# The prologue of a graph-attention kernel in another order: loads, biases, statistics, terms and mask

## The chip, the cores and the metric

The kernel runs on all eight NeuronCores of one Trainium2 chip. Each core computes two of the sixteen batch items by itself and nothing is exchanged. The metric is the device time in microseconds (us) of the slowest core; the engines of a core (PE, DVE, ACT, POOL, SP) are those of the profile.

## The reference, cut to what matters

```
h = relu((x - mean) / sqrt(var + 1e-5))        # layer norm over the 512 features
q, k, v = h Wq + bq, h Wk + bk, h Wv + bv      # 16 heads of 32
scores = q k^T / sqrt(32); scores = -inf where adj == 0
attn = softmax(scores); out = x + (attn v) Wo + bo
```

x and adj are (16, 512, 512), adj as int32 (0 or 1); the four weights are 512x512 float32, 1 MB each.

## The kernel before, in words

A batch item on a core is four row tiles of 128 (`T`) and four chunks of 128 features (`C`); the 16 heads go in four groups of four (`G`, `HG`). Every float32 operand of a projection is split into a high part and a rest (`w_hi`/`w_lo`, `h_hi`/`h_lo`), and a projection is three products per chunk: hi by hi, hi by lo, lo by hi, so twelve matmuls (`project`, L930; `do_work`, L940). Before a group's scores can go through the exponential, the largest masked score of every query must be known: `maximum` (L981 on PE, L762 on DVE) computes q k^T once more into one of three banks and reduces it under the mask, 16 products for a group. Their sixteen columns (`top`) are turned by PE (item "m"), split (`top_hi`, `top_lo`) and written as two more rows beside q in `stacks`, a layout in which a head's parts lie below one another, filled by DMAs: twelve to a group and its q and k (`stack`, L387), two for the maxima.

The loop over groups computes the scores of one group, the maxima of the next and the projections of the one after. What the first group needs stands ahead of it as the **prologue**, a list of items (L69) that each engine walks in its own instruction order:

- "h" (four): DVE computes statistics (`layernorm_stats`) and normalises a tile in `x_sb` (`layernorm_apply`, L743), PE turns it (L961), ACT writes `h_hi` (L594), DVE `h_lo` (L783). The reciprocal deviation is a power on POOL (L535, L537).
- "q", "k": the projections of heads 0 to 3 into `parts`, then of heads 4 to 7 into `attn_hi`; ACT evacuates the high part with the bias (L591), DVE the rest (L779). `stack` follows on SP when the second has been split.
- "b" (four): PE turns the mask (L966), ACT writes `mask_k` (L611). The mask itself, `mask_q`, is made by DVE from the int32 adj tiles in `res` (`convert_mask`, L753, four instructions).
- "w", "w", "v", "v": the value projections of four tiles, into `v_sb` (L602). Within the first three, the 16 maxima of group 0 are laid between the thirds of a projection (L80). "m": the turned maxima.

Weights come to staging buffers by DMA; ACT copies the high part (`weights_hi`, L572), and POOL (L526) or DVE (L824) subtracts for the rest. The staging buffers are `probs` (Wq, Wk, then Wo over Wq) and `prob_sum` (Wv), so the first exponential waits for Wo's rest (L635). All loads are issued by SP in program order (L405 to L419); a DMA issue that cannot be accepted holds whatever is behind it on SP. PE begins with matmuls on an identity that compute nothing (`warm_up`, L1102). Items take turns over four PSUM banks (work0, work1, score0, score1; L334), so an item waits for the evacuation of the item four before it.

Of the kernel before, what the change touches and what calls it, by code (L numbers as in the profile page):

```python
# [30 lines left out]
P = 128  # L31
# [9 lines left out]
DMA = 16  # L41
# [27 lines left out]
PROLOGUE = list("hhhhqkqkbbbbwwvmv")  # L69
# [10 lines left out]
PROLOGUE_MAXIMA = {12: range(6), 13: range(6, 12), 14: range(12, 16)}  # L80
# [15 lines left out]
WEIGHTS_HI = {"q": 2, "k": 3, "v": 4, "o": 5}  # L96
VECTOR_CHUNKS = {"q": 2, "k": 2, "v": 0, "o": 0}
Q_LO_AT, CONVERT_AT = 2, 6
WARM_UP = (60, 24, 0)
# [70 lines left out]
def build_kernel(nc, x, adj, Wq, bq, Wk, bk, Wv, bv, Wo, bo, out):  # L170
# [38 lines left out]
    with ExitStack() as ctx:  # L209
# [41 lines left out]
        bias = {n: sb(f"bias_{n}", [P, G], F32) for n in "qkv"}  # L251
# [21 lines left out]
        x_in, adj_in, bias_in, res_in, last_res_in = map(sem, ["x_in", "adj_in", "bias_in", "res_in", "last_res_in"])  # L273
        w_in = {n: sem(f"w{n}_in") for n in "qkvo"}
        w_split = {n: sem(f"w{n}_split") for n in "qkvo"}
        first_x_in = [sem(f"first_x_in{t}") for t in range(T)]
        first_w_in, first_var, first_rstd, stack_ones = map(sem, ["first_w_in", "first_var", "first_rstd", "stack_ones"])
# [90 lines left out]
        def _(sp):  # L368
# [37 lines left out]
            Wq_chunks = Wq.rearrange("(c p) n -> p c n", p=P)  # L406
            sp.dma_start(staged("q")[:, 0:2, :], Wq_chunks[:, 0:2, :]).then_inc(first_w_in, DMA)
            sp.dma_start(staged("q")[:, 2:, :], Wq_chunks[:, 2:, :]).then_inc(w_in["q"], DMA)
            sp.dma_start(staged("k"), Wk.rearrange("(c p) n -> p c n", p=P)).then_inc(w_in["k"], DMA)
            for n, v in (("q", bq), ("k", bk), ("v", bv)):  # L410
                sp.dma_start(bias[n][:, :], v.rearrange("(g p) -> p g", p=P),  # L411
                             allow_slow_non_contiguous=True).then_inc(bias_in, DMA)
            sp.dma_start(bo_all[:, :], bass.AP(tensor=bo.tensor, offset=bo.offset,
                                               ap=[[0, P], [1, D]])).then_inc(bias_in, DMA)
            sp.dma_start(staged("v"), Wv.rearrange("(c p) n -> p c n", p=P)).then_inc(w_in["v"], DMA)
            load_adj(0)

            sp.wait_ge(w_split["q"], 2)
            sp.dma_start(staged("o"), Wo.rearrange("(c p) n -> p c n", p=P)).then_inc(w_in["o"], DMA)  # L419
            count = 0  # L420
            for n, kind in enumerate(PROLOGUE):
                count += kind in "hqkm"
                if kind == "k":
                    group = PROLOGUE[:n].count("k")
                    stack(group, count, (parts, attn_hi)[group], first=(group == 0))

# [793 lines left out]
```

## Time and profile before

| | |
|---|---|
| median of 3 runs | 267.76 us (267.37 to 269.74) |
| the profiled execution | 269.61 us, span of its slowest core (core 0) 267.8 us |
| spans of cores 0 to 7 | 267.8, 267.4, 264.6, 265.2, 266.8, 260.6, 264.9, 263.1 us |
| mean granted TensorE clock of the cores | 0.967 to 0.987 |
| busy on core 0 | PE 90%, DVE 62%, ACT 54%, POOL 53% |
| the chain that ended last, core 0 | PE 59%, SP's queue 10%, DVE 8%, issue 7%, ACT 5%, POOL 4%, DMA 4% |

The profile's page is of one core and one execution. A share of busy time is a mean over the whole span; the prologue is the first fifth of it, and there the shares are others. In the chain of waits, "SPq" is SP issuing a DMA, "issue" is time for which the profile has no cause. In a timeline, the time of a merged row (x12) runs from the first start to the last end.

### The profile page before, as it was taken

What the parts mean: (1) busy time and instruction counts of PE and PEld (TensorE: products, weight loads), DVE (VectorE), ACT (ScalarE), POOL (GpSimd) and SP (SyncE); (2) the same over time, 40 slices, a digit from 0 to 9 for tenths busy, and PEclk for the clock granted to TensorE, in tenths of its full rate; (3) what the DMA queues carried; (4) which work ended last, traced back from release to release, by engine and by line L of the source; (5) the groups of instructions that cost most, each with busy time, mean ns of one, the idle gap of its engine ahead of it and who ended that gap; (6) DMA issues with size and microseconds to landing.
All of it is one profiled execution on the core that took longest, in us unless ns stands there. A gap on an engine that the chain in (4) does not pass through costs nothing.

```text
span 267.8 us, 3896 instructions; the slowest of 8 cores (260.6 to 267.8 us)
## 1 busy us (share of the span) xinstructions
PE 242.2 (90%) x1236; PEld 146.9 (55%) x1236; DVE 165.7 (62%) x366; ACT 144.6 (54%) x252; POOL 142.5 (53%) x111
## 2 busy tenths in 40 slices
PE   7599489999789989997999999999999799998995
PEld 7487278756355636632566565656535266522563
DVE  2772659467689965678767056914797579255044
ACT  1442451254656685656674758555864544597720
POOL 5446614006951793389267835874588437774100
PEclk9869869999999999997999999999999999999999
DMA  7869988300820286045005400369118101110004
GB/s 148 275 95 324 273 205 186 109 0 0 191 48 2 49 189 162 0 106 132 2 1 134 104 2 0 80 157 259 56 38 202 42 0 39 43 42 0 2 0 157
DMA packets 16676, 25.82 MB, mean 96 GB/s; under 512 B 3984, under 2 KB 4240, under 8 KB 16656
## 3 DMA queue, kind: packets, MB, share of 16 engines
q1 hardware_dynamic: 16592, 25.56, 37.8%
q8 instruction: 10, 0.16, 0.2%
q14 instruction: 10, 0.08, 0.1%
q10 hardware_dynamic: 64, 0.02, 0.0%
HBM read 10.75 MB, written 2.10 MB: 48 GB/s over the span
## 4 chain that ended last, share of the span: by engine, by line
PE 59%; SPq 10%; DVE 8%; issue 7%; ACT 5%; POOL 4%; DMA 4%; ACTq 0%; POOLq 0%; DVEq 0%
PE work L936 19%; PE value L1041 9%; PE score L1016 8%; PE max L990 8%; PE score L1015 6%; DVE max L769 3%; DMA res<-in_adj_dram 3%; SPq L393 3%; ACT probs L648 3%; SPq L411 3%; SPq L375 2%; DVE mask_q L759 2%; PE work L1050 2%; POOL prob_sum L523 2%; ACT score L654 1%
## 5 line engine op out<-in xcount | busy, mean ns | idle before, releaser
L769 DVE CUSTOM_DVE_ANT_0 max<-max,mask_q 128x512 f32<-128x512 f32 x128 | 87.0, 709 | 46.6 <-PE max L990 43.3
L648 ACT ACTIVATE probs<-score 128x512 f32<-128x512 f32 x128 | 73.3, 596 | 50.6 <-PE score L1016 46.1
L1016 PE MATMUL score<-stacks 98*128 98x512 f32 x128 | 67.6, 546 | 5.2 <-ACT score L654 5.2
L523 POOL TENSOR_TENSOR prob_sum<-prob_sum,probs 128x512 f32<-128x512 f32 x49 | 62.2, 1296 | 11.3 <-ACT probs L648 11.0
L516 POOL TENSOR_TENSOR prob_sum<-probs 128x512 f32<-128x512 f32 x28 | 36.3, 1317 | 49.5 <-ACT recip L606 24.8
L990 PE MATMUL max<-stacks 96*128 96x512 f32 x128 | 50.5, 411 | 0.5 <-DVE top L769 0.5
L1015 PE MATMUL score<-mask_k,identb 128*128 128x512 bf16 x96 | 37.4, 389 | 2.3 <-DMA stacks<-top_lo 1.3
L1041 PE MATMUL value<-probs,v_sb 128*32 128x512 f32 x256 | 34.9, 617 | 0.0
L990 PEld LDWEIGHTS max<-stacks 96*128 96x128 f32 x128 | 24.2, 192 | 15.2 <-DVE top L769 8.8
L1016 PEld LDWEIGHTS score<-stacks 98*128 98x128 f32 x128 | 25.3, 197 | 9.8 <-ACT probs L648 8.4
L1015 PEld LDWEIGHTS score<-mask_k,identb 128*128 128x128 bf16 x96 | 9.3, 97 | 33.8 <-issue 25.0
L654 ACT CAST score<-mask_k 128x512 f32<-128x512 bf16 x32 | 18.9, 590 | 1.5
L769 DVE DVE_READ_ACCUMULATOR2_ANT top<- 128x1 f32 x128 | 18.1, 141 | 0.0
L499 POOL TENSOR_TENSOR attn_lo<-attn,attn_hi 128x512 fp32r<-128x512 f32 x4 | 5.4, 1360 | 18.4 <-ACT attn_hi L672 18.4
L936 PE MATMUL work<-h_hi,wq_hi 128*128 128x512 f32 x28 | 12.1, 433 | 0.5 <-ACT mask_k L611 0.5
L602 ACT COPY v_sb<-work 128x512 f32<-128x512 f32 x7 | 4.1, 586 | 15.4 <-PE work L936 15.4
L1041 PEld LDWEIGHTS value<-probs,v_sb 128*32 128x32 f32 x256 | 5.5, 109 | 12.1 <-issue 10.7
L493 POOL TENSOR_TENSOR attn<-attn,newton 128x512 f32<-128x512 f32 x7 | 10.2, 1462 | 2.8 <-DVE newton L805 2.8
L936 PE MATMUL work<-wv_hi,h_hi 128*128 128x512 f32 x28 | 11.7, 418 | 0.0
L936 PE MATMUL work<-h_hi,wk_hi 128*128 128x512 f32 x28 | 11.1, 398 | 0.5 <-POOL wk_lo L530 0.5
L936 PE MATMUL work<-h_lo,wq_hi 128*128 128x512 f32 x28 | 11.2, 402 | 0.0
L936 PE MATMUL work<-wv_hi,h_lo 128*128 128x512 f32 x28 | 11.2, 401 | 0.0
(143 smaller groups left out, 385.1 us busy)
## 6 DMA issues: line engine op xcount, KB each, us to landing
stacks<-parts SPq DMA_DIRECT2D x84, 128.0 KB, 2.3
x_sb<-in_x_dram SPq DMA_DIRECT2D x12, 256.0 KB, 5.1
stacks<-attn_hi SPq DMA_DIRECT2D x12, 128.0 KB, 2.4
probs<-in_L_gnn_Wq_dram SPq DMA_DIRECT2D x2, 512.0 KB, 7.9
probs<-in_L_gnn_Wk_dram SPq DMA_DIRECT2D x1, 1024.0 KB, 11.4
prob_sum<-in_L_gnn_Wv_dram SPq DMA_DIRECT2D x1, 1024.0 KB, 13.3
res<-in_adj_dram SPq DMA_DIRECT2D x4, 256.0 KB, 8.2
probs<-in_L_gnn_Wo_dram SPq DMA_DIRECT2D x1, 1024.0 KB, 12.1
```

Source lines behind the costliest of these rows:

```text
L393: sp.dma_start(stacks[DH * r:DH * (r + 1), slot, :, j, :].bitcast(F32), source[DH * j:DH * (j + 1), pair, :].bitcast(F32)).then_inc(first_ ...
L493: pool.tensor_tensor(attn[:, g % 2, :], attn[:, g % 2, :], newton[:, :], ALU.mult).then_inc(attn_scaled, 1)
L516: pool.tensor_tensor(prob_sum[:, j, :], probs[:, 0, j, :], probs[:, 1, j, :], ALU.add).then_inc(add_done, 1)
L523: pool.tensor_tensor(prob_sum[:, j, :], prob_sum[:, j, :], probs[:, s % 2, j, :], ALU.add).then_inc(add_done, 1)
L648: act.activation(probs[:, s % 2, j, :], score_bank[j % 2][:, :], ACT.Exp, scale=SCALE).then_inc(exp_done, 1)
L654: act.copy(score_bank[j % 2][:, :], mask_k[:, s, :]).then_inc(score_seeded, 1)
L769: dve.tensor_tensor_reduce(scores[:, :], scores[:, :], mask_q[:, t, :], 1.0, NEG_MAX, ALU.add, ALU.max, top[:, j * T + t:j * T + t + 1]).t ...
L936: mm = pe.matmul(to[:, :], lhs, rhs, start=(n == 0), stop=(n == len(pairs) - 1))
L990: pe.matmul(max_bank_of(phase, g, n)[:, :], q_stack[0:3 * DH, slot, j, t * P:(t + 1) * P], k_stack[0:3 * DH, slot, j, :], start=True, stop ...
L1015: pe.matmul(to[:, :], identb[:, :], mask_k[:, s, :], start=True, stop=False)
L1016: pe.matmul(to[:, :], k_stack[0:3 * DH + 2, slot, j, s * P:(s + 1) * P], q_stack[0:3 * DH + 2, slot, j, :], start=False, stop=True, skip_g ...
L1041: mm = pe.matmul(value_bank[DH * j:DH * (j + 1), :], v_sb[:, s, h * DH:(h + 1) * DH], probs[:, s % 2, j, :], start=(s == 0), stop=(s == T ...
```

## The change

Nine points to the prologue; the instructions of the loop over groups stay, except that the twelve matmuls of every q, k and v projection come grouped by kind of product rather than by chunk.

1. bq, bk and bv are loaded as rows (four rows of 512 B each) by three DMAs from ACT's queue, turned by one PE matmul and copied to `bias_cols`, in place of three loads with one element to a descriptor on SP; bo's load goes behind all stacks of the prologue.
2. Wk is loaded and copied in two halves, as Wq was.
3. adj is loaded ahead of Wv; Wo is issued behind the first stack rather than before it. The next item's x also waits for the maxima rows.
4. DVE normalises tiles 0 and 1 before the statistics of tiles 2 and 3.
5. The first projections start on `h_hi` and `w_hi` alone and wait for `h_lo` and `w_lo` between the groups of products.
6. Wk's rest is all DVE's; POOL's half of Wq's rest waits for the last normalised tile.
7. ACT copies Wq's high part after the first two tiles, Wo's after the first value projection.
8. The value projections, and with them the maxima, come before the mask's transposes.
9. The 24 idle matmuls ahead of the first q become 36 between the second and the third tile.

SP's queue at the start of the program, before:

```order
L371 DMA x_sb<-in_x_dram 128x512 x4
L407 DMA probs<-in_L_gnn_Wq_dram 128x2x512
L408 DMA probs<-in_L_gnn_Wq_dram 128x2x512
L409 DMA probs<-in_L_gnn_Wk_dram 128x4x512
L411 DMA bias_q<-in_L_gnn_bq_dram 128x4x1
L411 DMA bias_k<-in_L_gnn_bk_dram 128x4x1
L411 DMA bias_v<-in_L_gnn_bv_dram 128x4x1
L413 DMA bo_all<-in_L_gnn_bo_dram 128x512
L415 DMA prob_sum<-in_L_gnn_Wv_dram 128x4x512
L375 DMA res<-in_adj_dram 128x512 x4
L419 DMA probs<-in_L_gnn_Wo_dram 128x4x512
L393 DMA stacks<-parts 32x2x512 x12
```

and with the change (`res` holds adj):

```order
L377 DMA x_sb<-in_x_dram 128x512 x4
L414 DMA probs<-in_L_gnn_Wq_dram 128x2x512
L415 DMA probs<-in_L_gnn_Wq_dram 128x2x512
L414 DMA probs<-in_L_gnn_Wk_dram 128x2x512
L415 DMA probs<-in_L_gnn_Wk_dram 128x2x512
L381 DMA res<-in_adj_dram 128x512 x4
L417 DMA prob_sum<-in_L_gnn_Wv_dram 128x4x512
L399 DMA stacks<-parts 32x2x512 x12
L428 DMA probs<-in_L_gnn_Wo_dram 128x4x512
```

Four issues left the queue between Wk and adj, and Wo moved behind the twelve issues of the first stack.

ACT's queue from Wv's copy to the maxima's high part, before:

```order
L581 CAST wv_hi<-prob_sum 128x2048
L591 ACTIVATE attn_hi<-score,bias_q 128x512
L591 ACTIVATE attn_hi<-score,bias_k 128x512
L611 ACTIVATE mask_k<-work 128x512 x2
L611 ACTIVATE mask_k<-score 128x512 x2
L581 CAST wo_hi<-probs 128x2048
L602 COPY v_sb<-work 128x512 x2
L602 COPY v_sb<-score 128x512
L599 ACTIVATE top_hi<-score 16x128
```

and with the change:

```order
L591 CAST wv_hi<-prob_sum 128x2048
L601 ACTIVATE attn_hi<-score,bias_cols 128x512 x2
L612 COPY v_sb<-work 128x512
L591 CAST wo_hi<-probs 128x2048
L612 COPY v_sb<-work 128x512
L612 COPY v_sb<-score 128x512
L621 ACTIVATE mask_k<-score 128x512
L621 ACTIVATE mask_k<-work 128x512 x2
L621 ACTIVATE mask_k<-score 128x512
L609 ACTIVATE top_hi<-score 16x128
```

Wo's copy now stands ahead of two evacuations and all of the mask, and the mask's four copies stand directly before the maxima's.

The diff, cut to what the items above need:

```diff
-PROLOGUE = list("hhhhqkqkbbbbwwvmv")
+PROLOGUE = list("hhhhqkqkwwvbbbbmv")
-PROLOGUE_MAXIMA = {12: range(6), 13: range(6, 12), 14: range(12, 16)}
+PROLOGUE_MAXIMA = {8: range(6), 9: range(6, 12), 10: range(12, 16)}
-WARM_UP = (60, 24, 0)
+WARM_UP = (60, 36)
+FIRST_LN = {"stats": 8, "moments": 10, "var": 11, "applied": (5, 6, 12, 13)}
...
 # SP
-            for n, v in (("q", bq), ("k", bk), ("v", bv)):
-                sp.dma_start(bias[n][:, :], v.rearrange("(g p) -> p g", p=P),
-                             allow_slow_non_contiguous=True).then_inc(bias_in, DMA)
-            sp.dma_start(bo_all[:, :], bass.AP(tensor=bo.tensor, offset=bo.offset,
-                                               ap=[[0, P], [1, D]])).then_inc(bias_in, DMA)
+            load_adj(0)
             sp.dma_start(staged("v"), Wv.rearrange("(c p) n -> p c n", p=P)).then_inc(w_in["v"], DMA)
-            load_adj(0)
-            sp.wait_ge(w_split["q"], 2)
-            sp.dma_start(staged("o"), Wo.rearrange("(c p) n -> p c n", p=P)).then_inc(w_in["o"], DMA)
...
                     stack(group, count, (parts, attn_hi)[group], first=(group == 0))
+                    if group == 0:
+                        sp.wait_ge(w_split["q"], 2)
+                        sp.dma_start(staged("o"), Wo.rearrange("(c p) n -> p c n", p=P)).then_inc(w_in["o"], DMA)
...
 # POOL
-            for name in "qk":
-                weights_lo(name)
+            pool.wait_ge(ln_step, FIRST_LN["applied"][T - 1])
+            weights_lo("q")
+            pool.wait_ge(w_split["q"], 2)
             pool.wait_ge(w_split["k"], 2)
...
 # ACT
+            for k, v in enumerate((bq, bk, bv)):
+                act.dma_start(bias_rows[G * k:G * (k + 1), :], v.rearrange("(g p) -> g p", p=P)).then_inc(bias_in, DMA)
-            weights_at = {0: "q", 4: "k", 6: "v", 12: "o"}
+            weights_at = {2: "q", 4: "k", 6: "v", 9: "o"}
...
 # DVE
+            dve.wait_ge(first_rstd, 1)
+            layernorm_apply(0, (0, 1))
             layernorm_stats(0, (2, 3))
...
 # PE
             warm_up(WARM_UP[0])
+            pe.wait_ge(bias_in, 3 * DMA)
+            pe.transpose(max_bank[0][:, 0:3 * G], bias_rows[:, :], identf[0:3 * G, 0:3 * G]).then_inc(bias_turned, 1)
...
+                    if nth == 2:
+                        warm_up(WARM_UP[1])
+                    pe.wait_ge(ln_step, FIRST_LN["applied"][nth])
                 if kind in "qk":
+                    pe.wait_ge(hi_ready, T)
+                    pe.wait_ge(w_hi_done, WEIGHTS_HI[kind])
+                    do_work(kind, nth, prologue_bank(n), 0)
                     pe.wait_ge(split_ready, T)
+                    do_work(kind, nth, prologue_bank(n), 1)
                     pe.wait_ge(w_split[kind], 2)
+                    do_work(kind, nth, prologue_bank(n), 2)
```

## Rows read from the trace of the kernel before

**Rows 1.** Chain of waits, core 0, in order of time: start us, us, what
```profile
6.20 4.87 SPq L411
...
13.64 4.20 SPq L375
...
20.42 8.36 DMA res<-in_adj_dram
...
49.94 0.27 PE score L969
```

**Rows 2.** Timeline, DVE, core 0: start us, us, engine, line, operation, tiles [idle before]
```profile
9.71 4.17 DVE L750 TENSOR_SCALAR x_sb<-x_sb,moments,rstd 128x512 f32<-128x512 f32 x4
...
17.51 1.23 DVE L827 TENSOR_TENSOR wk_lo<-probs,wk_hi 128x1024 fp32r<-128x1024 f32 x1
...
24.90 0.75 DVE L779 SCALAR_TENSOR_TENSOR parts<-work,bias_k,parts 128x512 fp32r<-128x512 f32 x1 [2.57 <-ACT parts L591]
...
38.62 0.70 DVE L769 CUSTOM_DVE_ANT_0 max<-max,mask_q 128x512 f32<-128x512 f32 x1 [3.11 <-issue]
```

**Rows 3.** Single lines, core 0: durations in ns min/median/max, first and last start
```profile
L750 DVE TENSOR_SCALAR x_sb<-x_sb,moments,rstd x8: 539/542/2579, 9.7 to 84.3; 128x512 f32<-128x512 f32 x8
...
L759 DVE TENSOR_SCALAR mask_q<-res x4: 414/414/4377, 28.8 to 33.8; 128x512 bf16<-128x512 int32 x4
```

**Rows 4.** The same view of the mask conversion on core 7
```profile
L759 DVE TENSOR_SCALAR mask_q<-res x4: 417/421/421, 25.9 to 26.9; 128x512 bf16<-128x512 int32 x4
```

**Rows 5.** Timeline, POOL, core 0
```profile
11.17 2.43 POOL L530 TENSOR_TENSOR wq_lo<-probs,wq_hi 128x1024 fp32r<-128x1024 f32 x1 [0.36 <-ACT wq_hi L576]
...
28.38 4.52 POOL L530 TENSOR_TENSOR wv_lo<-prob_sum,wv_hi 128x2048 fp32r<-128x2048 f32 x1 [3.78 <-ACT wv_hi L581]
```

**Rows 6.** Timeline, ACT, core 0
```profile
11.56 1.05 ACT L578 CAST wq_hi<-probs 128x1024 fp32r<-128x1024 f32 x1 [0.47 <-DMA probs<-in_L_gnn_Wq_dram]
...
34.95 1.08 ACT L611 ACTIVATE mask_k<-work 128x512 bf16<-128x512 bf16 x2 [4.65 <-PE work L966]
```

**Rows 7.** Timeline, PE, core 0
```profile
17.47 0.68 PE L936 MATMUL work<-h_hi,wq_hi 128*128 128x512 f32 x1
...
23.97 0.39 PE L936 MATMUL score<-h_hi,wq_hi 128*128 128x512 f32 x1
...
26.69 0.39 PE L936 MATMUL score<-h_hi,wk_hi 128*128 128x512 f32 x1
...
53.98 0.59 PE L1016 MATMUL score<-stacks 98*128 98x512 f32 x1
```

**Rows 8.** Timeline, PE, core 1, in the first projection
```profile
17.34 0.63 PE L936 MATMUL work<-h_lo,wq_hi 128*128 128x512 f32 x1
17.77 0.63 PE L936 MATMUL work<-h_hi,wq_lo 128*128 128x512 f32 x1
```

**Rows 9.** Timeline, PE, core 7: the first score
```profile
48.81 0.59 PE L1016 MATMUL score<-stacks 98*128 98x512 f32 x1
```

**Rows 10.** Stretches, core 0: us, busy (x) of PE, PEld, DVE, ACT, POOL, PEclk, DMA share, GB/s
```profile
7.00:8.00 1.00, 1.00 (x15) 0.98 (x12) 0.27 (x1) 0.00 (x0) 0.00 (x0) 1.00 0.97 315
...
21.00:29.60 8.60, 8.44 (x36) 6.68 (x36) 2.30 (x3) 3.63 (x4) 4.78 (x3) 1.00 1.04 357
```

**Rows 11.** The same view on core 1
```profile
16.75:21.14 4.39, 4.39 (x11) 3.47 (x11) 1.23 (x1) 0.01 (x1) 4.25 (x2) 0.51 0.69 179
```

**Rows 12.** Timeline, SP, core 0
```profile
25.68 7.87 SPq L393 DMA_DIRECT2D stacks<-parts  x12
```

**Rows 13.** DMA issues, core 0, 0 to 60 us: KB each, median us to landing
```profile
stacks<-attn_hi SPq DMA_DIRECT2D x12, 128.0 KB, 2.4
...
probs<-in_L_gnn_Wo_dram SPq DMA_DIRECT2D x1, 1024.0 KB, 12.1
...
bias_q<-in_L_gnn_bq_dram SPq DMA_DIRECT2D x1, 2.0 KB, 11.1
...
stacks<-top_lo ACTq DMA_DIRECT2D x1, 8.0 KB, 2.0
```

More of the change, by code:

```diff
@@ L250, in build_kernel @@
         bo_all = sb("bo_all", [P, D], F32)
-        bias = {n: sb(f"bias_{n}", [P, G], F32) for n in "qkv"}
+        bias_rows = sb("bias_rows", [3 * G, P], F32)
+        bias_cols = sb("bias_cols", [P, 3 * G], F32)
+        bias = {n: bias_cols[:, G * k:G * (k + 1)] for k, n in enumerate("qkv")}
         identb = sb("identb", [P, P], BF16)
@@ L443, in _ @@
                                 sp.wait_ge(work_full, T)
+                                sp.wait_ge(rows_in, 2 * DMA)
                             else:
@@ L621, in _ @@
                 if n == PROLOGUE.index("q"):
-                    act.wait_ge(bias_in, 4 * DMA)
+                    act.wait_ge(bias_turned, 1)
+                    act.copy(bias_cols[:, :], max_bank[0][:, 0:3 * G]).then_inc(bias_ready, 1)
+                    act.wait_ge(bias_ready, 1)
                 evacuate(kind, nth, prologue_bank(n), n, None if kind == "b" else 0,
@@ L732, in layernorm_stats @@
                     dve.bn_stats(stats[:, t, :], x_sb[:, t, :]).then_inc(ln_step, 1)
-                wait_alone(dve, ln_step, b * LN_STEPS + (2 * tiles[0] + 2))
+                if b == 0 and tiles[0] == 2:
+                    wait_alone(dve, ln_step, FIRST_LN["stats"])
+                else:
+                    wait_alone(dve, ln_step, b * LN_STEPS + (2 * tiles[0] + 2))
                 for t in tiles:
@@ L945, in do_work @@
                     hi, lo = w_hi[kind], w_lo[kind]
-                    project(bank_, [pair for c in range(C) for pair in
-                                    ((hi[:, c, cols], h_hi[:, c, :]), (hi[:, c, cols], h_lo[:, c, :]),
-                                     (lo[:, c, cols], h_hi[:, c, :]))], part)
+                    project(bank_, [pair for weights, rows in ((hi, h_hi), (hi, h_lo), (lo, h_hi))
+                                    for pair in ((weights[:, c, cols], rows[:, c, :]) for c in range(C))], part)
                 if kind in "vw":
@@ L951, in do_work @@
                         cols = slice((nth + 2) * P, (nth + 3) * P)
-                    project(bank_, [pair for c in range(C) for pair in
-                                    ((h_hi[:, c, cols], w_hi["v"][:, c, :]), (h_hi[:, c, cols], w_lo["v"][:, c, :]),
-                                     (h_lo[:, c, cols], w_hi["v"][:, c, :]))], part)
+                    project(bank_, [pair for rows, weights in ((h_hi, w_hi), (h_lo, w_hi), (h_hi, w_lo))
+                                    for pair in ((rows[:, c, cols], weights["v"][:, c, :]) for c in range(C))], part)
                 if kind == "o":
@@ L1124, in _ @@
                 if kind == "w":
-                    pe.wait_ge(w_split["v"], 1)
+                    pe.wait_ge(w_hi_done, WEIGHTS_HI["v"])
                 products = list(PROLOGUE_MAXIMA.get(n, ()))
+                if products and products[0] == 0:
+                    pe.wait_ge(bias_ready, 1)
                 if kind == "m":
@@ L1133, in _ @@
                     for part in range(PARTS):
+                        if part == PARTS - 1:
+                            pe.wait_ge(w_split["v"], 1)
                         do_work(kind, nth, prologue_bank(n), part)
```

63 lines of the change are left out of this document (32 added, 31 removed).

## The prediction, made before the kernel had run

> **What bounds the kernel now.** I read the spans by core first, then the chain of waits of core 0, then its timelines engine by engine up to the first score, then the same points on the other cores. The reader should see that the program has two parts: a prologue up to the first score, at 53.98 us on core 0 [rows 7], and the loop over groups, 267.8 - 53.98 = 213.8 us. On core 7 the first score is at 48.81 us [rows 9] and the span 263.1, so the loop takes 214.3: nearly the same. The cores differ by their prologues, and the change touches only those; what it saves until the first score should come out at the end, if nothing in the loop is tied to a fixed time.
>
> In the prologue the chain runs through SP. The issue of one bias load holds SP for 4.87 us, then the first adj tile's for 4.20 us, and the last adj tile lands 8.36 us after 20.42 [rows 1]. DVE had finished the first group's k at 25.65 [rows 2] and begins the mask's conversion at 28.8. Of its four instructions three take 0.41 us and one 4.38 [rows 3], while POOL runs a subtraction from 28.38 to 32.90 [rows 5]. On core 7, where adj was there in time, the last conversion starts at 26.9 and all take 0.42 [rows 4]. Likewise one normalisation takes 2.58 us instead of 0.54 [rows 3], beside POOL's subtraction of 11.17 to 13.60 [rows 5]. So DVE's single-source instructions between SBUF tiles stall for POOL's two-source ones here. The Trainium skill, GPSIMD Engine Reference, Specifications, says that POOL's SBUF interfaces are shared with VectorE; the rows agree. Then come the mask's transposes on PE, and only at 38.62 the first of the 16 reductions [rows 2], which last until 49.94 [rows 1]: 11.3 us, the pace of one reduction in 0.7 us. The tail to the first score is 4.0 us, in which PE is busy throughout.
>
> **The change part by part, on core 0.**
>
> *Normalisation.* Before, DVE ends all four tiles at 9.71 + 4.17 = 13.88 [rows 2]. Now tiles 0 and 1 are normalised before the later statistics, POOL's Wq half waits for the last tile, and nothing stalls DVE: tiles 2 and 3 follow the second power, which is over before POOL's 11.17 [rows 5], and the first two tiles' rests, which end at about the same time: two times 0.54 from 11.1, 12.1. ACT may not write their high parts before Wq's second copy ends, at 11.56 + 1.05 = 12.6 [rows 6]; two writes of 0.6 (a mask tile of the same size takes 0.54 in [rows 6]) give 13.8. That is when the first projection may start, against 17.47 [rows 7]: 3.7 us earlier. The 36 idle matmuls stand in PE's way between 9.5 and 11.9 us at the pace of 15 in 1 us [rows 10]; at the lower clock, slower by 0.43 to 0.23 [rows 8, 7], they would take 4.5, end at 14.0 and cost up to 2 us. I take the first, since PE does not pause before them now.
>
> *q and k.* Twelve full-speed matmuls take 26.69 - 23.97 = 2.72 us [rows 7]. The first eight of q run from 13.8 to 15.7. The last four need Wq's rest: DVE has the last `h_lo` at 14.5 (one reduction-sized instruction, 0.7, behind ACT) and then needs 1.23 us for a half [rows 2], 15.7; q ends at 16.6. Wk's rest is now two such instructions, done at 18.1, hidden by k's first eight matmuls (until 18.5); k ends at 19.4. From PE's end of k to the end of DVE's rest took 25.65 - 23.97 = 1.7 us; so 21.1 against 25.65, **4.5 us** earlier. POOL's half of Wq and its memsets lie beside this. The bias transposition (one small matmul, one ACT copy of about 0.3 us behind Wk's copy) is covered if its rows land in time.
>
> *Mask.* adj is now issued at about 5 us, with no bias column ahead. With 1.05 MB at 357 GB/s [rows 10], 2.9 us, behind Wq's landing at 11.56: Wk 14.5, adj 17.4, Wv 20.3. So the conversion starts at 21.1, when DVE is ready, and takes 1.4 us as in [rows 4]: 22.5 against 34.2.
>
> *Start of the maxima.* PE needs 2 x 2.72 us more for the second q and k: 24.8. The first value projection's first third (0.9 us) and two products follow at once: 26.2, since the mask's transposes are behind. DVE has k's rest at 24.8 + 1.7 = 26.5. First reduction at 26.6 against 38.62: **12.0 us** earlier. The first head's three stack loads are issued by 21.1 + 3 x 0.66 [rows 12] and land 2.4 us later [rows 13], at 25.5: in time. The reductions keep their 11.3 us: 37.9.
>
> *Tail.* What stood ahead of the maxima is now behind. PE's last third ends at 36.9; ACT evacuates two value tiles until 38.1, then four mask tiles at 0.54 us [rows 6], 40.3; high part and rest of the maxima until 40.9; two issues and 2.0 us to landing [rows 13], 2.7 together: first score at 43.6. So 5.7 us instead of 4.0: **1.7 us back**. Net 53.98 - 43.6 = **10.4 us**.
>
> *Wo.* Now issued at 21.1 + 7.9 [rows 12] = 29.0 us. Behind its landing stand, on ACT, its copy (2 x 1.05), two value tiles (1.2), the mask (2.2), the maxima (0.6) and the rows (2.7): 8.8 us. First score at 37.8 + L, with L its landing time. L is bounded below by 2.4 + 2.9 = 5.3 us and above by the 12.1 us it took behind 2 MB [rows 13]. I take 6, as the queue ahead of it holds only the stack's last loads. That gives 43.8: no cost, but no slack either. POOL's subtraction (4.5 us for this size [rows 5]) ends near 41.7, before the first exponential.
>
> *Moved without price.* bo's load is used in the second item only; x for the second item is loaded at 44 instead of 43.3 and first read some 20 us later; the grouping of products changes no count. Each at nothing; cover gone, each costs its own wait in the loop, under 1 us.
>
> *The clock.* On core 1 the granted clock is 0.51 from 16.75 to 21.14 [rows 11], its matmuls start 0.43 us apart [rows 8] against 0.23: at the lower level, 1.2 GHz. Eight of them cost 8 x 0.2 = 1.6 us. PE had been thinly busy before. The change leaves such a thin stretch between the third tile and q, and the time is the slowest of eight cores, so I charge it once, in full; its bounds are 0 and, with the idle matmuls slow as well, 3.6 us.
>
> **Sum**: 10.4 - 1.6 = 8.8 us. Profiled: 269.61 - 8.8 = 260.8. The profiled execution stands 1.85 us above the median of the runs, 267.76; from that, 259.0.
>
> **Rivals.**
> 1. *The conversion is still caught* by POOL's Wv subtraction (Wv lands early, k late by 0.3 us): ends at 27, maxima at 28.5; 1.9 us lost, 260.9.
> 2. *Wo decides, the other side.* Every us of L above 6 delays the first score by one. On a core with the slow clock the path is 39.4 + L: at 8 us 261.2, at 12.1 us 265.3; from L = 14.6 the kernel is slower than before. For it: stack loads and Wo now share the queue, and ACT stands in order. Against it: nothing large is ahead of Wo any more.
> 3. *Bias rows land late.* PE waits for them ahead of the first transposition at 8.2 us. By the landing of ACT's rows, 2.0 us [rows 13], they are there by 5; by that of the bias columns, 11.1 us, at 13: everything shifts by 4.8 us, 263.8. In the Trainium skill, DMA: Bandwidth & Descriptors, Issuing engines are not separate DMA queues, I read that transfers issued from different engines run on the same 16 DMA engines, and that spreading the issue saves only its own time, usually small. By the rule taken strictly the biases would be no sooner; the 4.87 us [rows 1] say that here the issue is not small.
> 4. *adj comes no earlier*, the engines and not the issue being its bound: 28.8, maxima at 31.8, 5.2 us lost: 262.6 without the clock's charge. The DMA engines' share is 1.04 in [rows 10], which speaks for it; that SP sat 4.87 us on one load, against.
> 5. *The loop gives it back*, something in it being tied to time: near 267. Cores 0 and 7 speak against.
>
> **Chances.** Forecast 0.68, rival 1 0.06, rival 2 0.12 (of it 0.02 slower than before by over 1%), rival 3 0.05, rival 4 0.04, rival 5 0.05. Predicted: 259.0 us. Range: 256.6 (no clock charge, and 0.8 us from loads that land sooner without the columns) to 263.8 (rival 3); outside lie rival 5, the worse half of rival 2 and a little below. A difference under 1%, 2.7 us, cannot be told from none: faster is below 265.1. Faster 0.68 + 0.06 + 0.08 + 0.05 + 0.04 = 0.91; same 0.06; slower 0.03.
>
> **What would show it.** First q matmul near 14 to 16 us; no bias issue over 1 us on SP; adj landed by 18; four conversions of 0.42 us; first reduction at 26.6 to 28.5 and the last 11.3 later; first score at 43.6 to 45.5; loop 213 to 214.5. Wrong if ACT waits for Wo (L over 6), if a conversion takes 4 us, if PE waits before the first transposition, or if the loop grows.

## The result, and the profile after

The changed kernel takes 264.75 us (median of 4 runs, 263.85 to 266.43), the kernel before on the same chip 268.19 us (4 runs, 267.37 to 269.74): ratio 0.9887 [0.9844, 0.9929], 3.4 us or 1.1% faster. The forecast was 259.0 us with a range to 263.8. The sign is right, but the gain is 3.4 us where 8.8 were foretold, and the time lies outside the range. A second series on another occasion gave 264.87 us and 0.9883.

The profiled execution of the changed kernel took 264.86 us. Spans and clocks by core:

```profile
core 0: 256.1 us, clock 1.000
core 1: 263.0 us, clock 0.981
...
core 4: 257.0 us, clock 1.000
...
core 6: 263.0 us, clock 0.987
```

Before, core 0 was the slowest with 267.8; now it is the fastest, 11.7 us better, and cores 1 and 6 set the time. The busy shares of the page, now of core 6, hardly moved (PE 91%, DVE 61%, ACT 55%, POOL 53%). DMA's share of the chain that ended last grew from 4% to 8%, and ACT's from 5% to 9%.

First core 0, on which the forecast was made. The timelines of DVE and PE; columns as in [rows 2]:

```profile
21.08 1.66 DVE L772 TENSOR_SCALAR mask_q<-res 128x512 bf16<-128x512 int32 x4
...
26.52 0.69 DVE L782 CUSTOM_DVE_ANT_0 max<-max,mask_q 128x512 f32<-128x512 f32 x1
```

```profile
13.58 1.16 PE L952 MATMUL work<-h_hi,wq_hi 128*128 128x512 f32 x4 [1.19 <-DVE h_lo L796]
```

Foretold were a first projection at 13.8, a conversion from 21.1 to 22.5 and a first reduction at 26.6; they came at 13.58, at 21.08 to 22.74 and at 26.52. [Rows 7] had 17.47 and [rows 2] 38.62 for the ends of this stretch. The mask's conversion, which [rows 3] show with one instruction of 4.38 us, is caught by POOL's subtraction on no core; the single line on core 6, which answers to [rows 3, 4]:

```profile
L772 DVE TENSOR_SCALAR mask_q<-res x4: 421/422/424, 24.0 to 25.0; 128x512 bf16<-128x512 int32 x4
```

Over all cores it takes 1.42 to 1.77 us for the four; before, it took 4.8 to 5.8 us on six of the eight. Now, on six cores, its first instruction starts while POOL is still clearing `stacks` (a memset, 17.90 to 21.46 us on core 0), and takes 0.64 to 0.77 us instead of 0.42.

Now core 6. Its chain of waits, start, duration, what:

```profile
31.92 9.36 DMA probs<-in_L_gnn_Wo_dram
...
41.30 1.90 ACT wo_hi L591
43.20 0.97 ACT v_sb L612 x2
44.17 1.00 ACT mask_k L621 x2
...
45.21 5.53 PE work L952 x16
```

and the timelines of ACT, SP, DVE and PE there:

```profile
31.71 0.59 ACT L612 COPY v_sb<-work 128x512 f32<-128x512 f32 x1 [3.01 <-PE work L952]
41.30 1.90 ACT L591 CAST wo_hi<-probs 128x2048 fp32r<-128x2048 f32 x1 [9.01 <-DMA probs<-in_L_gnn_Wo_dram]
```

```profile
5.18 2.96 SPq L381 DMA_DIRECT2D res<-in_adj_dram  x4
...
24.07 7.81 SPq L399 DMA_DIRECT2D stacks<-parts  x12
31.92 0.59 SPq L428 DMA_DIRECT2D probs<-in_L_gnn_Wo_dram  x1
```

```profile
29.41 0.69 DVE L782 CUSTOM_DVE_ANT_0 max<-max,mask_q 128x512 f32<-128x512 f32 x1
...
46.27 0.28 DVE L799 SCALAR_TENSOR_TENSOR top_lo<-score,top_hi 16x128 fp32r<-16x128 f32 x1 [5.47 <-ACT top_hi L609]
```

```profile
15.47 2.04 PE L952 MATMUL work<-h_hi,wq_hi 128*128 128x512 f32 x4 [2.78 <-DVE h_lo L796]
...
43.74 0.40 PE L980 MATMUL work<-identb,mask_q 128*128 128x128 bf16 x4 [2.93 <-ACT v_sb L612]
...
45.21 1.72 PE L952 MATMUL work<-wv_hi,h_hi 128*128 128x512 f32 x4 [0.21 <-ACT mask_k L621]
...
50.85 0.58 PE L1030 MATMUL score<-stacks 98*128 98x512 f32 x1
```

ACT has evacuated the first value tile and then waits 9.01 us for Wo, with two value tiles, the mask's copies and the maxima queued behind. DVE has its last reduction at 40.7 and then idles 5.47 us; PE pauses 2.93 us for a bank. Before, ACT's copy of Wo began at 32.3 to 36.9 us on the eight cores, did not wait for the load, and ended within 1 us of the first reduction. PE's first four matmuls on core 6 take 2.04 us where core 0 has 1.16; the granted clock there is 0.50 from 15.5 to 18.0 us.

The chain shows a second slow stretch. It leaves the maxima and runs through PE's last value projection (the row at 45.21, 5.53 us). Behind the pause PE is granted half the clock again (0.50 from 47.0 to 48.0 us), and the projection's twelve matmuls take 4.45 us where core 0 needs 2.86. On cores 1 and 5 the chain takes the same way; on cores 0 and 2 it runs through the maxima's rows.

Wo is issued at 29.0 to 31.9 us and takes 6.2, 9.7, 8.6, 6.8, 7.0, 9.5, 9.4 and 7.0 us on cores 0 to 7. The first score follows the landing by 8.2 to 9.6 us, so it comes at 43.4 to 50.9. The loop, here from the first exponential (0.7 us behind the first score) to the end of the span, takes 211.5 to 214.8 us; before, 210.7 to 213.6.

### The profile page after: what moved, and what is told of

Read it like the earlier page. It is cut to its first block, busy times and chain, and to the rows that moved or that the text cites. A ratio compares the mean times of both kernels' runs of the same rounds, so it can differ in the third digit from the quotient of the medians.

```text
span 263.0 us, 3929 instructions; the slowest of 8 cores (256.1 to 263.0 us)
## 1 busy us (share of the span) xinstructions
PE 239.4 (91%) x1249; PEld 144.5 (55%) x1249; DVE 161.2 (61%) x367; ACT 144.6 (55%) x254; POOL 138.9 (53%) x110
## 4 chain that ended last, share of the span: by engine, by line
PE 58%; ACT 9%; DMA 8%; issue 7%; SPq 7%; POOL 7%; DVE 4%; ACTq 0%; DVEq 0%; POOLq 0%
PE work L952 21%; PE value L1055 8%; PE score L1030 8%; PE max L1004 7%; PE score L1029 6%; SPq L399 6%; DMA probs<-in_L_gnn_Wq_dram 4%; DMA probs<-in_L_gnn_Wo_dram 4%; POOL prob_sum L522 3%; ACT probs L660 3%; PE work L1064 2%; POOL prob_sum L529 2%; DVE max L782 2%; ACT score L666 1%; PE max L1049 1%
## 5 line engine op out<-in xcount | busy, mean ns | idle before, releaser
L660 ACT ACTIVATE probs<-score 128x512 f32<-128x512 f32 x128 | 73.3, 596 | 48.1 <-PE score L1030 45.2
L1055 PE MATMUL value<-probs,v_sb 128*32 128x512 f32 x256 | 34.0, 603 | 0.0
L601 ACT ACTIVATE parts<-work,bias_cols 128x512 fp32r<-128x512 f32 x14 | 9.6, 688 | 17.9 <-PE work L952 17.9
L792 DVE SCALAR_TENSOR_TENSOR parts<-work,bias_cols,parts 128x512 fp32r<-128x512 f32 x14 | 10.5, 747 | 3.2 <-ACT parts L601 3.2
L952 PE MATMUL work<-h_hi,wq_hi 128*128 128x512 f32 x28 | 9.1, 452 | 3.2 <-DVE h_lo L796 2.8
L499 POOL TENSOR_TENSOR attn<-attn,newton 128x512 f32<-128x512 f32 x7 | 10.5, 1494 | 2.8 <-DVE newton L818 2.8
L1055 PEld LDWEIGHTS value<-probs,v_sb 128*32 128x32 f32 x256 | 5.4, 108 | 11.7 <-issue 10.5
L536 POOL TENSOR_TENSOR wo_lo<-probs,wo_hi 128x2048 fp32r<-128x2048 f32 x1 | 4.5, 4544 | 13.4 <-ACT wo_hi L591 13.4
L952 PEld LDWEIGHTS work<-h_hi,wq_hi 128*128 128x128 f32 x28 | 5.3, 206 | 7.8 <-DVE h_lo L796 3.8
## 6 DMA issues: line engine op xcount, KB each, us to landing
prob_sum<-in_L_gnn_Wv_dram SPq DMA_DIRECT2D x1, 1024.0 KB, 14.1
```

The costliest lines, as they stand in the source:

```text
L499: pool.tensor_tensor(attn[:, g % 2, :], attn[:, g % 2, :], newton[:, :], ALU.mult).then_inc(attn_scaled, 1)
L660: act.activation(probs[:, s % 2, j, :], score_bank[j % 2][:, :], ACT.Exp, scale=SCALE).then_inc(exp_done, 1)
L952: mm = pe.matmul(to[:, :], lhs, rhs, start=(n == 0), stop=(n == len(pairs) - 1))
L1055: mm = pe.matmul(value_bank[DH * j:DH * (j + 1), :], v_sb[:, s, h * DH:(h + 1) * DH], probs[:, s % 2, j, :], start=(s == 0), stop=(s == T ...
```

## The experiments

Each ran beside the kernel before on its chip (268.1 to 268.4 us). A ratio is to that kernel, with its 95% interval; where one first score is given, it is the latest of the eight cores in the profiled execution.

### What the bias rows are worth

**Edit 1 alone, on the kernel before.** Bias rows by ACT, turned by PE; bo's load stays on SP.

```diff
-            for n, v in (("q", bq), ("k", bk), ("v", bv)):
-                sp.dma_start(bias[n][:, :], v.rearrange("(g p) -> p g", p=P), ...
...
+            for k, v in enumerate((bq, bk, bv)):
+                act.dma_start(bias_rows[G * k:G * (k + 1), :], v.rearrange("(g p) -> g p", p=P)).then_inc(bias_in, DMA)
```

> The kernel before with one edit of the change: bq, bk and bv as rows by ACT's queue, turned by PE; bo stays on SP. In e5 the columns on SP cost 6 us against e1. Theory A: no bias issue on SP, Wv and adj issued at 5 to 8 us, adj landed by 21 (Wv is ahead of it) instead of up to 28.8, conversion at 25 to 26 us as on cores 5 and 7 before, unless POOL's Wv subtraction catches it; first score 48 to 51 on all cores, 262.5 to 264.5 us: more than the whole change gained. Rival: SP's wait was hidden; 267 to 268 us.

265.37 us, 0.9896 [0.9853, 0.994]: as much as the whole change. With this edit in place the other eight add 0.6 us (264.75), which these intervals do not tell from nothing. The single line of the conversion on core 0, which answers to [rows 3]:

```profile
L763 DVE TENSOR_SCALAR mask_q<-res x4: 417/422/422, 25.7 to 26.7; 128x512 bf16<-128x512 int32 x4
```

It starts 3.1 us earlier than the 28.8 before and meets no subtraction. On all cores the conversion takes 1.42 us, the first reduction is at 32.6 to 34.7 (before, 33.5 to 38.6), the first score at 50.2 at the latest. It removes most of the difference between cores.

**The change without edit 1.** Biases as columns and bo on SP between Wk and adj; Wo is issued ahead of the first stack, so this compares with the kernel "Wo early in the changed kernel" of the next section.

```diff
+            for k, v in enumerate((bq, bk, bv)):
+                sp.dma_start(bias_cols[:, G * k:G * (k + 1)], v.rearrange("(g p) -> p g", p=P), ...
+            sp.dma_start(bo_all[:, :], ...).then_inc(bo_in, DMA)
             load_adj(0)
```

> Wo early as in e1, but the biases again as columns (one element to a descriptor) on SP between Wk and adj, bo's load behind them, no turned rows. If the blocked SP queue held adj back, adj lands at 22 to 25 us (before: up to 28.8), the conversion waits for it, the first reduction is 2 to 6 us later than in e1, and Wo is later too: 262 to 265 us. If the order of the items alone makes the gain, it equals e1 within 1 us.

269.15 us, 1.0048 [1.001, 1.0086]; with the rows on ACT the same kernel takes 263.0, 6.1 us less. SP's timeline on core 0:

```profile
5.13 0.95 SPq L417 DMA_DIRECT2D bias_cols<-in_L_gnn_bq_dram  x1
6.12 0.71 SPq L417 DMA_DIRECT2D bias_cols<-in_L_gnn_bk_dram  x1
6.88 4.65 SPq L417 DMA_DIRECT2D bias_cols<-in_L_gnn_bv_dram  x1
...
12.87 2.76 SPq L381 DMA_DIRECT2D res<-in_adj_dram  x4
```

One 2 KB load again holds the queue for 4.65 us, as in [rows 1], and adj is issued at 12.87 instead of 5.2; everything behind it moves, and first reductions come at 30.2 to 35.7. Without edit 1, and with Wo early, the other edits gain nothing: the interval lies just above 1.

### What Wo's place costs

**Wo late, alone, on the kernel before.**

```diff
-            sp.wait_ge(w_split["q"], 2)
-            sp.dma_start(staged("o"), ...).then_inc(w_in["o"], DMA)
...
                     stack(group, count, (parts, attn_hi)[group], first=(group == 0))
+                    if group == 0:
+                        sp.wait_ge(w_split["q"], 2)
+                        sp.dma_start(staged("o"), ...).then_inc(w_in["o"], DMA)
```

> The kernel before with one edit of the change: Wo is issued behind the first stack. Theory A (this edit costs): issued near 33.5, landed 6 to 10 us later at 40 to 43, ACT's copy, which stands ahead of the first value tile, then ends at 42 to 45 instead of 38.8 at the latest; v, mask of the banks and the maxima's last products wait: first score 1 to 4 us later than before, 268.5 to 272 us. Rival (Wo's early load was in the way of adj and the stack before): 266 us or less.

270.32 us, 1.0077 [1.004, 1.0114], 1.9 us slower than before. ACT's copy of Wo starts at 39.8 to 42.4 on the cores.

**Wo early in the changed kernel.** The reverse: issued ahead of the first stack.

> The changed kernel with Wo issued right behind Wv (once Wq's rest is made), ahead of the first stack, as before the change. Theory A (the slowest cores lose 5 us because ACT, in order, waits for Wo's landing, 8.6 to 9.7 us after an issue near 30 us, ahead of two value tiles, the mask and the maxima): Wo lands by about 26, ACT's copy waits for nothing, the first score is at 43.4 to 45.5 us on all cores and the time is 259 to 260.5 us. Rival B (the tail itself, four mask copies behind the maxima, costs the time, whatever Wo does): first score stays at 47 to 51 on the slow cores, 264 to 265 us. Rival C (Wo and the first stack's loads collide, which is why it was put behind): the first reduction moves from 26.5-29.4 to 29-32 us and half of the gain or more is lost, 262 or slower.

263.0 us, 0.9816 [0.9747, 0.9886], 1.9 us better than the change (264.9), though the two intervals overlap a little. No core waits for Wo, yet the first score is only at 48.0. The timeline of PE on core 4, and a stretch there (columns as in [rows 10]):

```profile
29.06 1.17 PE L1002 MATMUL max<-stacks 96*128 96x512 f32 x2 [3.22 <-DMA stacks<-parts]
```

```profile
30.00:32.00 2.00, 2.00 (x6) 1.58 (x5) 1.39 (x4) 0.00 (x0) 0.00 (x0) 0.50 0.91 217
```

Now the first head's stack loads are late (on this core the last of them takes 6.54 us from issue to landing, 2.3 in the change), PE waits 3.22 us for them, and is then granted half the clock. So Wo early and Wo late are both wrong places; each collides with something of the stack.

**SP waits for Wo before the second stack.**

```diff
                         sp.dma_start(staged("o"), ...).then_inc(w_in["o"], DMA)
+                        sp.wait_ge(w_in["o"], DMA)
```

> The changed kernel with SP waiting for Wo's landing before it issues the second stack. If Wo is slow because twelve 128 KB stack loads share the DMA engines with it, its landing time falls from 6.2-9.7 us to about 5.3 us on all cores and the time to 260-262 us (the second stack, issued 5 us later, ends near 42, still ahead of its use at 43). If it is slow because all eight cores read the same megabyte of HBM at that moment, it stays at 6 to 9.7 us and the time stays at 264 or grows, as the second stack is then late.

264.4 us, 0.9868 [0.9811, 0.9924]: not told apart from the change. Wo lands in 5.4 to 7.4 us instead of 6.2 to 9.7, so on the slow cores some 2 us of its landing come from the twelve stack loads issued behind it. The wait only moves, though. PE on core 0:

```profile
46.65 0.50 PE L1005 MATMUL max<-stacks 96*128 96x512 f32 x1 [2.20 <-DMA stacks<-attn_hi]
```

**ACT copies Wo last**, behind the maxima's rows.

> The changed kernel, Wo issued as late as in it, but ACT's copy of Wo moved behind the maxima's rows, so that value tiles and mask no longer stand behind the wait. The exponential still waits for Wo's rest on POOL (4.5 us). Theory A: maxima's rows land near 44 on all cores; copy at max(41.3, landing), POOL's rest ends at 47.8 or so on the slow cores, first exponential there instead of at 51.5: 260.5 to 262 us. On cores where Wo lands at 35 it is later than now, about 47.8 against 44: the cores come together. Rival B: no gain.

265.13 us, 0.9901 [0.9863, 0.9939], the same as the change. Nothing in the prologue waits for Wo, and first scores come at 44.0 to 47.1. But the copy starts at 42.1 to 44.3, POOL's subtraction of 4.5 us [rows 5] follows, and the first exponential, which needs it, starts at 48.7 to 51.0. Wo holds two ends: the maxima through ACT's order, and the exponential through POOL.

### What the rest of the forecast is worth without Wo

**No load of Wo**, and the same **with 52 idle matmuls** between the second and third tile and **28 more before the first q** (the change has 36 and none). ACT copies the staging buffer as it stands, so the output projection uses wrong weights.

```diff
-                        sp.dma_start(staged("o"), ...).then_inc(w_in["o"], DMA)
...
-WARM_UP = (60, 36)
+WARM_UP = (60, 52, 28)
...
+                    if kind == "q" and nth == 0:
+                        warm_up(WARM_UP[2])
```

> The changed kernel without the load of Wo: ScalarE copies the staging buffer as it stands, at the same place in its order, so the output projection uses the wrong weights and the rest of the work is unchanged. Theory A (the forecast failed in the term for Wo's landing, and in no other): no core waits ahead of the copy; first reduction at 26.5 to 29.4 us as in the changed kernel, first score 17 us behind it, 43.5 to 46.4; the loop's 211 to 214.5 us; 259.5 to 261.5 us in all, ratio about 0.972. Theory B (behind Wo's wait another term is mis-sized just as much, the mask's copies or the lower clock): first scores stay beyond 47 on some core and the time at 263 or more.

> The same, Wo's load left out, with the idle matmuls 52 and 28 as in the version with quarters. Theory A: no core below full clock in the first projection, q on all cores by 14.8, slowest first score at 45.5 instead of 46.4: 259 to 260.5 us. This is what the time would be if Wo cost nothing; the version with quarters, 261.8, then still pays 1.5 to 3 us for it. Theory B: within 1 us of that version, Wo being hidden there entirely.

261.52 us, 0.9747 [0.9665, 0.983], and 260.21 us, 0.9704 [0.9638, 0.977]. The load of Wo costs the change 3.2 us, theory A's place but not the whole of the gap. In the first kernel seven cores have their first score at 43.7 to 45.2, and core 0 at 47.06. PE there:

```profile
15.03 2.05 PE L951 MATMUL work<-h_hi,wq_hi 128*128 128x512 f32 x4 [2.72 <-DVE h_lo L795]
16.88 1.91 PE L951 MATMUL work<-h_lo,wq_hi 128*128 128x512 f32 x4
18.58 1.91 PE L951 MATMUL work<-h_hi,wq_lo 128*128 128x512 f32 x4
20.29 1.39 PE L951 MATMUL work<-h_hi,wk_hi 128*128 128x512 f32 x4
21.52 1.09 PE L951 MATMUL work<-h_lo,wk_hi 128*128 128x512 f32 x4
```

```profile
15.00:19.00 4.00, 3.97 (x9) 3.15 (x10) 4.00 (x5) 1.74 (x3) 0.02 (x1) 0.50 0.96 274
```

The granted clock is 0.50, 1.2 GHz, behind a pause of 2.72 us, and the twelve matmuls of q take 20.29 - 15.03 = 5.26 us instead of 2.72; with the slow start of k the loss is 2.9 us. (The row names DVE's `h_lo` as what ended the pause; the code waits there for ACT's last `h_hi`, which ends at about the same time.) With more idle matmuls PE pauses 0.52 us at most, the first four matmuls take 1.17 to 1.22 us on every core, and the latest first score is at 45.04; the median is 1.3 us lower, though the two intervals overlap.

**The more idle matmuls on the change itself**, Wo loaded as in the change, and **the change once more** beside it.

> The changed kernel with the idle matmuls of e8 and nothing else. Theory A (Wo decides): the first q's clock is full on all cores, the first reduction at 26.5 to 27.5, but the first score stays tied to Wo's landing, issued at 29 and landed 6 to 9.7 us later: 263 to 264.5 us. Rival (the clock in q and k, not Wo, was the loss): 261 to 262 us.

> The changed kernel itself on this chip, as the base for the other three: 0.985 to 0.992 of before; landing time of Wo 6 to 10 us by core, first score 43 to 51 us, following Wo's landing by 8.2 to 9.6 us on each core.

264.49 us (0.9858) against 264.87 (0.9883 [0.984, 0.9926]): no difference. Wo lands in 6.3 to 9.2 us in the one and in 6.8 to 9.5 in the other. One might think that the slow clock is hidden behind Wo. It is not: it lies ahead of Wo's issue, and in the change its two cores, 1 and 6, are the two on which Wo is issued last (30.70 and 31.92). Here the clock is full on all cores, yet Wo is issued at 30.1 to 31.0, no earlier than in the change on average. What PE gained was lost on SP. The issue of the first stack, on core 5 of the changed kernel measured again and of the one with more idle matmuls:

```profile
23.08 7.68 SPq L399 DMA_DIRECT2D stacks<-parts  x12
```

```profile
21.04 9.03 SPq L399 DMA_DIRECT2D stacks<-parts  x12
```

It takes 7.7 to 7.8 us on every core in both series of the change and also without Wo's load; with the more idle matmuls it takes 8.6 to 9.2 us on every core, and 8.4 to 9.3 where Wo's load is left out as well. So it is not Wo that lengthens it. Why idle matmuls on PE should, no run shows. The full clock may then be worth more than the 1.3 us above.

### Versions that spread Wo's load

**Four quarters of 256 KB, one behind each head of the first stack.**

```diff
                 (in the loop over the heads j of the first stack)
+                    if first:
+                        sp.wait_ge(w_split["q"], 2)
+                        sp.dma_start(staged("o")[:, j:j + 1, :], ...).then_inc(w_in["o"], DMA)
...
-                act.wait_ge(w_in[name], DMA)
+                act.wait_ge(w_in[name], 4 * DMA if name == "o" else DMA)
```

> The changed kernel with Wo in four loads of 256 KB, one behind the three loads of each head of the first stack. So far: late and whole, Wo lands 6.2 to 9.7 us after its issue and holds ACT; early and whole, it holds the first head's loads (first reduction 27.4 to 30.0 instead of 26.5). Theory A (order in SP's queue is all that matters, and both have slack if interleaved): first head as in the changed kernel, first reduction 26.5 to 28.5; a head now costs 3 x 0.66 + 0.5 us of issue, under the 2.8 us in which its four maxima are reduced; last quarter issued near 31 and landed by 33.5 to 35, first score 43.4 to 45.5 on all cores, 259 to 260.5 us. Rival (the memory that all cores read at once is the bound, whatever the order): Wo lands after 37 on the slow cores, 262 to 264 us.

262.86 us, 0.9788 [0.9741, 0.9835]. First reductions at 26.5 to 29.1, ACT's copy at 34.8 to 39.5, the last first score at 48.1.

**The same with the idle matmuls 52 and 28.**

> As e6, with 52 idle matmuls instead of 36 between the second and third tile and 28 more (some 1.6 us) between the last tile's transposition and the first q. If the lower clock that cores 1 and 6 of the changed kernel show in the first q (0.50 from 14 or 15 to 18 us; four matmuls in 2.05 us instead of 1.16) comes from PE's pauses before it, no core shows it any more and the slowest core gains 1 to 1.7 us over e6, 258 to 259.5 us. If the idle matmuls delay the third tile or the first q, the first q starts 0.5 us later everywhere and the time is that of e6 or 0.5 more.

261.83 us (261.19 to 262.35), 0.9757 [0.9717, 0.9798]: the fastest version with the right result, 6.6 us faster than before and 3 us than the change. q starts at 14.1 to 14.8 on all cores. Wo still holds ACT, for 9.02 us on core 5, the slowest, and 7.70 us on core 4, whose timeline is:

```profile
29.73 0.58 ACT L611 COPY v_sb<-work 128x512 f32<-128x512 f32 x1 [3.06 <-PE work L951]
38.02 1.91 ACT L590 CAST wo_hi<-probs 128x2048 fp32r<-128x2048 f32 x1 [7.70 <-DMA probs<-in_L_gnn_Wo_dram]
```

Against the 260.21 without Wo, 1.6 us are left.

**The quarters one, two and one behind the first three heads**, and **with it ACT's copy two items later**.

> Quarters of Wo further ahead: one behind the first head's stack loads, two behind the second's, one behind the third's, none behind the fourth's; idle matmuls as in e8. In e6 the last quarter was issued at 32.6 on core 4 and landed at 37.0, and ACT still waited 5.9 us for it. Theory A: last quarter issued near 30 and landed by 34 to 36, ACT's wait falls to 3 to 4.5 us, its copy ends with the third value tile (37), first score 43.5 to 45.5 on all cores, 260 to 261.5 us. Rival (PE needs the fourth head's loads sooner, or memory is the bound): equal to e8, 261.5 to 262.5 us.

> As e10, with ACT's copy of Wo two items later, behind the value tiles of the second and third projection, right ahead of the mask's copies. Theory A: the value tiles are evacuated when PE ends them, PE does not pause before the mask's third transposition; the copy (1.9 us) then stands between 37.5 and 39.4, which is 1.4 us later than in e10 where Wo has landed by 34, and equal where it lands at 36: first score 44.5 to 46, 260.5 to 262 us, so no better than e10. If it is better by 1 us, ACT's wait cost PE more than the copy costs the tail.

262.41 us, 0.9765 [0.9722, 0.9808], the same as the even spread. The copy starts at 34.1 to 36.4, up to 2.7 us earlier than the even spread's latest, but on core 7 PE waits 2.25 us for a later head. The later copy is worse: 265.37 us, 0.9888 [0.9847, 0.9929], with the copy at 40.4 to 43.7 and first scores up to 51.0. Once Wo is there by 36, waiting with its copy costs 3 us. In the first of the two, core 3 shows the stall of rival 1. DVE's single line and POOL's timeline there:

```profile
L772 DVE TENSOR_SCALAR mask_q<-res x4: 408/609/4814, 21.8 to 23.2; 128x512 bf16<-128x512 int32 x4
```

```profile
23.06 4.67 POOL L536 TENSOR_TENSOR wv_lo<-prob_sum,wv_hi 128x2048 fp32r<-128x2048 f32 x1 [0.72 <-ACT wv_hi L591]
```

The last conversion starts 0.1 us behind POOL's subtraction and takes 4.81 us, as long as that runs. The kernel shown below these two has the same on its core 3, 4.80 us.

**One load of Wo, issued by ACT** ahead of the last evacuation of the second projections, with the idle matmuls.

```diff
+                if n == 7:
+                    act.wait_ge(w_split["q"], 2)
+                    act.dma_start(staged("o"), ...).then_inc(w_in["o"], DMA)
                 evacuate(kind, nth, prologue_bank(n), n, ...)
```

> Wo in one load as in the changed kernel, issued by ScalarE ahead of its last evacuation of the second projections (near 25 to 27 us, while SP is still issuing the first stack), with the idle matmuls 52 and 28. Theory A (what sets the landing is the time of the issue, and sharing the engines with the first stack is cheap once the first head's loads are out): lands by 33 to 36, no wait of ScalarE over 2 us, first scores 44 to 47, 261 to 262.5 us. Theory C (the transfers share the engines whatever queue issued them): PE waits 1 to 3 us for a head of the first stack between 27 and 33, first reduction or later ones late on some cores, 262 to 264 us.

267.75 us, 0.999 [0.9955, 1.0025]: the whole gain is gone, worse than either theory said. The issue is recorded at 22.6 to 23.7 us on the eight cores, earlier than I had expected: it falls just ahead of the third load of the first head. The chain of waits on core 4, then PE and a stretch there:

```profile
23.14 10.48 DMA stacks<-parts
```

```profile
33.66 1.22 PE L1003 MATMUL max<-stacks 96*128 96x512 f32 x2 [7.15 <-DMA stacks<-parts]
```

```profile
28.00:33.00 5.00, 0.00 (x0) 0.00 (x0) 0.00 (x0) 0.00 (x0) 0.41 (x1) 0.77 1.06 266
```

The first head's stack load takes 10.48 us where it took 2.3, and PE does nothing for 7.15 us, with the DMA share at 1.06. Another issuing queue did not keep the megabyte out of the small loads' way. The run changes the queue and the moment of the issue together, so how much of the harm is due to the moment stays open. The Trainium skill, DMA: Bandwidth & Descriptors, Issuing engines are not separate DMA queues, says that transfers from all issuing engines interleave on the same 16 DMA engines; the run agrees.

## Why the prediction was wrong

The step that failed is the one that put Wo's landing time at 6 us. It stood between bounds of 5.3 and 12.1, and I took the value near the lower one "as the queue ahead of it holds only the stack's last loads". What was missed stands behind it in the queue, though rival 2 had named the shared queue: twelve loads of the second stack, issued within 8 us, which cost some 2 us on the slow cores (the run in which SP waits). And the time of a kernel is that of its slowest core: core 0 had 6.2, three of eight had 9.4 to 9.7.

Worked out by the prediction's own terms for the slowest core, 6 (us):

| term | predicted | core 6 |
|---|---|---|
| first q matmul | 13.8 | 15.47 |
| first reduction | 26.6 (28.2 with the clock's charge) | 29.41 |
| Wo issued | 29.0 (30.6) | 31.92 |
| Wo's landing time | 6 | 9.4 |
| from landing to first score | 8.8 | 9.55 |
| first score | 43.8 to 45.4 | 50.85 |
| loop | 213.8 | 212.15 |

The first score is 5.7 us behind the 45.2 of the forecast's sum: 3.4 us are Wo's landing time, 1.3 its later issue, 0.75 the tail, and 0.2 the difference of 45.4 and 45.2. The loop gives 1.65 us back. The remaining 1.7 us of the difference between 264.75 and 259.0 is the correction for the profiled execution: before, it lay 1.85 us above the median and I carried that over, while the changed kernel's lies 0.1 above. The other series of the kernel before came out at 268.1 to 268.4, so the 267.76 shown was itself some 0.4 us low.

Point by point:

- **Normalisation, q, k, mask, start of the maxima.** On core 0 within 0.3 us of the forecast at the four points shown above. Other cores are up to 2.9 us later in the first reduction.
- **Bias rows** (rival 3): in time. PE turns them at 6.7 to 8.2 us and waits for nothing.
- **adj no earlier** (rival 4): did not happen; it was issued at 5.2 us and there when DVE came. The issue was the bound, as the two runs on edit 1 show from both sides.
- **Conversion caught** (rival 1): not in the changed kernel's two profiles, but seen on one core of each of two variants. There the last conversion started 0.1 us behind the subtraction, so it is not excluded.
- **Wo decides** (rival 2): this happened, and I had given it 0.12. Its formula, 39.4 + L, gives 48.8 for L = 9.4 against 50.85 measured; the missing 2 us are core 6's later q (ACT could copy the second half of its Wq only at 13.09, 11.29 on core 0) and the slower tail.
- **The tail behind Wo's landing**, 8.8: measured 8.2 on core 0, 9.55 on cores 1 and 6. There ACT's wait pauses PE for 2.93 (core 6) and 3.21 us (core 1), and four matmuls behind it take 1.72 to 1.91 us instead of 1.09. The first score then waits for PE and not for the maxima's rows; the forecast's sum had no term for this second slow stretch.
- **The clock's charge**, 1.6 with bounds 0 and 3.6: right in size for the changed kernel, whose cores 1 and 6 lose about 1.5 us in the first projection; core 0 of the kernel without Wo loses 2.9. It lies ahead of Wo's issue and adds to it. The 36 idle matmuls stand ahead of the third tile; behind the last tile PE pauses 1.1 to 2.8 us until ACT has written its high part, and nothing fills that.
- **The loop gives it back** (rival 5): no. The loop is as long as before.

Whether Wo alone explains the miss: no. It accounts for 3.2 us of the 5.75, since without its load the kernel takes 261.52. The other 2.5, 261.52 against 259.0, are in that kernel, up to rounding, 1.6 for the correction (its profiled execution lies 0.3 above the median, not 1.85) and 1.0 for its slowest core, core 0: first score 1.9 us behind 45.2, loop 0.9 shorter. The first q there is 1.2 us late and the clock costs 2.9 us where 1.6 were charged. That these two make up the 1.9 is argued from the times, no run separates them. With the pause filled and Wo gone the time is 260.21.

Left open, beside the longer issue on SP: why Wo's landing differs between cores by 3.5 us. With the second stack held back 2 us of difference remain. Stretches of core 5, a slow one, and of core 0 just behind the issue of Wo (29.2 us on core 5):

```profile
31.00:33.00 2.00, 2.00 (x11) 1.60 (x10) 1.64 (x6) 0.00 (x0) 0.00 (x0) 1.00 0.67 58
```

```profile
31.00:33.00 2.00, 2.00 (x10) 1.45 (x8) 1.60 (x5) 0.00 (x0) 0.00 (x0) 1.00 0.91 328
```

On core 5 the engines are 67% busy at 58 GB/s, so packets there take several times longer per byte. That eight cores ask for the same megabyte within 3 us could do it, but no run varied that, and it remains an idea.

## What to carry to other kernels

Before a load is moved later, write down what stands behind its consumer in that engine's order, and give its landing the value of the slowest core under the traffic that will be behind it in the queue, not only ahead. A small load with one element to a descriptor is priced by what it holds up on its queue, here more than all eight other edits together. A large load that must run beside small urgent ones is best cut up and laid between them: quarters behind each head gained 2 us over one piece, and one piece issued beside the first of them from a second queue lost 3. Idle matmuls that keep PE's clock up are not free either: look at the other engines' queues after adding them.

## What the runs showed of the hardware that I had not expected

- A 1 MB load running beside 128 KB loads stretched the landing of the slowest of those from 2.3 us to 6.5 when SP had issued it 7 us ahead of them, and to 10.5 when ACT issued it beside them.
- The same 1 MB load took 5.4 to 7.4 us with nothing issued behind it and 6.2 to 9.7 with twelve loads behind it.
- VectorE's conversion (one source, SBUF to SBUF) stalls for the whole rest of POOL's two-source subtraction when it starts 0.1 us behind it, 4.81 us instead of 0.42. Beside the last 0.4 to 0.5 us of a POOL memset it took 0.64 to 0.77 us. The 128 reductions, which read PSUM, average 0.71 us over the changed kernel, with POOL busy for 53% of the span.
- The length of PE's pause ahead of the first projection does not by itself say which clock follows: in the changed kernel a pause of 1.84 us (core 1) and one of 2.78 (core 6) were followed by 0.50, one of 2.54 (core 7) by full speed. Where more idle matmuls filled the pause, the clock between 14.8 and 17.0 us was 1.00 on every core of all six kernels that had them.
- With these idle matmuls on PE, SP's issue of twelve 128 KB loads took 8.4 to 9.3 us instead of 7.7 to 7.8 (16 cores against 24, with and without Wo's load). The cause is open.
